# Two register sets on TensorE, and degree sums added by transfers

**Profile.** One profiled execution on the slowest core, in us unless ns is written; L12 is line 12 of the kernel. 1 busy time (PEld: TensorE's weight loads), 2 busy tenths in 40 slices (PEclk: granted clock), 3 DMA queues, 4 the chain that ended last, 5 costly groups with the idle time before them and its releaser, 6 DMA issues.

```text
span 3295.4 us, 47687 instructions
## 1 busy us (share of the span) xinstructions
PE 2162.1 (66%) x12603; PEld 1217.0 (37%) x12659; DVE 2205.1 (67%) x3520; ACT 847.0 (26%) x1397; POOL 1638.9 (50%) x1455
## 2 busy tenths in 40 slices
PE   0488888887959799994962444434566565528563
PEld 0233333333434455553551111111456511118563
DVE  8999888887368700255043444445987699979777
ACT  0099433331001300022000111111344322206342
POOL 7400133331077777777005777777877777710000
PEclk9799999999989999997975555665569999955897
DMA  2000011112435344301905433335358633530453
GB/s 72 0 0 0 25 50 50 50 50 80 150 81 171 81 97 101 56 1 27 194 19 108 116 113 112 112 112 109 87 176 273 219 112 111 100 33 0 141 178 91
DMA packets 195115, 301.52 MB, mean 91 GB/s; under 512 B 120540, under 2 KB 133818, under 8 KB 194922
## 3 DMA queue, kind: packets, MB, share of 16 engines
q1 hardware_dynamic: 138986, 175.88, 17.0%
q0 software_dynamic: 40512, 62.87, 10.6%
q10 hardware_dynamic: 15552, 61.94, 6.1%
HBM read 191.65 MB, written 88.01 MB: 85 GB/s over the span
## 4 chain that ended last, share of the span: by engine, by line
PE 38%; POOL 19%; issue 16%; DVE 14%; DMA 6%; ACT 5%; ACTq 1%; DVEq 0%; SPq 0%; POOLq 0%; PEldq 0%
POOL arena L1294 19%; PE PS L536 13%; PE PS L680 9%; PE PS L865 6%; DMA arena<-T_att,idx 5%; ACT arena L512 4%; PE PS L962 3%; PE PS L474 2%; PE PS L949 1%; DVE arena L1185 1%; DVE arena L372 1%; DVE arena L558 1%; DVE arena L488 1%; PE PS L1231 1%; DVE arena L557 1%
## 5 line engine op out<-in xcount | busy, mean ns | idle before, releaser
L1294 POOL DMA_INDIRECT arena<-T_att,idx x864 | 846.7, 980 | 314.4 <-issue 230.0
L536 PE MATMUL PS<-arena 128*128 128x400 f16 (+2 forms) x4320 | 753.5, 319 | 244.9 <-issue 140.1
L1129 DVE TENSOR_REDUCE arena<-PS 128x1024 f32 (+1 forms) x432 | 502.1, 1211 | 319.0 <-PE PS L1096 319.0
L536 PEld LDWEIGHTS PS<-arena 128*128 128x128 f16 (+2 forms) x4320 | 445.2, 135 | 544.6 <-issue 353.2
L1467 POOL DMA_INDIRECT order<-arena x400 | 504.5, 1261 | 249.9 <-issue 249.9
L1096 PE MATMUL PS<-arena,pick 128*128 128x512 bf16 x812 | 312.5, 484 | 159.0 <-DVE arena L1129 145.8
L680 PE MATMUL PS<-arena 128*128 128x512 f16 (+1 forms) x1575 | 318.5, 361 | 88.6 <-issue 75.2
L557 DVE TENSOR_SCALAR arena<-arena 128x512 f16<-128x512 f16 x448 | 278.2, 621 | 62.0 <-PE PS L536 60.8
L1085 PE MATMUL PS<-ident_b,score_buf 128*32 128x128 bf16 x864 | 90.0, 267 | 305.4 <-ACT score_buf L1058 296.0
L614 POOL TENSOR_TENSOR rdeg<-rdeg,arena 128x1600 f32<-128x1600 f32 x48 | 154.2, 3214 | 265.3 <-ACT arena L598 265.3
L680 PEld LDWEIGHTS PS<-arena 128*128 128x128 bf16 x1575 | 148.0, 99 | 255.1 <-issue 103.9
(11 more groups left out here) (259 smaller groups left out, 2895.9 us busy)
## 6 DMA issues: line engine op xcount, KB each, us to landing
spill<-arena SPq DMA_DIRECT2D x108, 560.0 KB
arena<-spill ACTq DMA_DIRECT2D x108, 560.0 KB, 3.7
arena<-A SPq DMA_DIRECT2D x50, 800.0 KB, 4.5
A<-arena SPq DMA_DIRECT2D x50, 400.0 KB, 2.4
arena<-A SPq DMA_DIRECT2D x50, 400.0 KB, 3.2
arena<-T_att,idx POOLq DMA_INDIRECT x864
order<-arena POOLq DMA_INDIRECT x400
T_att<-h SPq DMA_DIRECT2D x2, 1600.0 KB, 12.4
```

The costliest lines, as they stand in the source:

```text
L536: return t.matmul(where, lhsT, rhs, start=False, stop=True, skip_group_check=True)
L1129: v.tensor_reduce(cmax[d][:, u:u + 2, bass.ds(i * SLOTS + half * GROUP + q // 2 * QUAD, QUAD)], PS[:, u * BANK:(u + 2) * BANK].rearrange(" ...
L1294: p.indirect_dma_start(out=ring1[:, b, j, :], out_offset=None, in_=T_att[d][:, :], in_offset=bass.IndirectOffsetOnAxis(ap=idx[:, d, k:k + ...
```

**Timings so far.**

| what | value |
|---|---|
| profiled execution, its own time | 3297.27 us |
| its span in the trace | 3295.4 us |
| granted clock of TensorE, mean of the span | 0.834 |
| TensorE (matmuls) busy | 2162.1 us, 66% |
| VectorE busy | 2205.1 us, 67% |
| GpSimd busy | 1638.9 us, 50% |
| ScalarE busy | 847.0 us, 26% |
| a strip's transfer to A, 400 KB, issue to landing (median of 50) | 2.4 us |
| the build, from first to last one-hot matmul and its copy | 361.7 to 800 us |
| granted clock of TensorE from 438 to 800 us | 1.00 |

**Task.**

```python
def _L0_gnn_ref(x, W_lin, W_agg, edge_index):
    row, col = (edge_index[0], edge_index[1])
    summed = jax.ops.segment_sum(x[row], col, num_segments=num_nodes)
    count = jax.ops.segment_sum(jnp.ones((row.shape[0],), x.dtype), col, num_segments=num_nodes)[:, None]
    agg = summed / jnp.maximum(count, 1.0)
    out = agg @ W_agg.T + x @ W_lin.T
    ...
h = jnp.maximum(_layernorm(x, axis=-1), 0.0)
x = x + _L0_gnn_ref(h, L0_gnn_W_lin, L0_gnn_W_agg, edge_index)
...                      # L1, L2: the same neighbours; L3: attention over the edges
```

**Modification.** TensorE's loop runs half as many times, over two turns each. Two sets of eight registers take the table entries: the set of the next turn is loaded before the chunks of the present one. GpSimd clears the running sum once, and then issues for each cell a transfer that reads the float16 strip and adds it to the float32 sum as it writes. Each strip has a semaphore of its own for that, and whoever waited for GpSimd's count waits for these.

```diff
-        cell_counted, dst_summed, dst_read = sem("cell_counted"), sem("dst_summed"), sem("dst_read")
+        dst_summed, dst_read = sem("dst_summed"), sem("dst_read")
+        cell_added = [sem(f"cell_added{s}") for s in range(RING_A)]
...
-            with t.Fori(0, CH[1] // RING_D) as g:
-                turn = load_row(t, cell_turn[:, bass.ds(g * RING_D, RING_D)], 1, BQ * BANK * (BANDS - 1) + CELLS)
+            def turns(regs, g):
+                t.load(regs, tabs[:, bass.ds(g * RING_D, RING_D)])
+
+            def chunks(regs, g):
                 for j in range(RING_D):
-                    t.wait_ge(slot_free, turn[j] & 63)
+                    turn = t.snap(regs[j], min_val=1, max_val=BQ * BANK * (BANDS - 1) + CELLS)
+                    t.wait_ge(slot_free, turn & 63)
                     t.wait_ge(dst_ready, g * RING_D + j + 1)
                     for b in range(BQ):
-                        last = add_to(t, PS[:, bass.ds((turn[j] & (BQ * BANK)) + b * BANK, QW)],
+                        last = add_to(t, PS[:, bass.ds((turn & (BQ * BANK)) + b * BANK, QW)],
                                       oh_s[j][:, b * P:(b + 1) * P], oh_d[j])
                     last.then_inc(chunk_done, 1)
+
+            here, after = ([t.alloc_register(f"turn{n}_{j}") for j in range(RING_D)] for n in range(2))
+            turns(here, 0)
+            with t.Fori(0, CH[1] // RING_D // 2) as i:
+                turns(after, 2 * i + 1)
+                chunks(here, 2 * i)
+                turns(here, 2 * i + 2)
+                chunks(after, 2 * i + 1)
...
-                    a.wait_ge(cell_counted, c - RING_A + 1)
+                    a.wait_ge(cell_added[c % RING_A], 16 * (c // RING_A))
...
             p.wait_ge(lo_ready, 1)
+            pool_link(p.memset(dst_sum, 0.0))
             for c in range(CELLS):
                 at = dst_sum[:, c % BANDS * BW:(c % BANDS + 1) * BW]
                 p.wait_ge(cell_out, c + 1)
-                if c < BANDS:
-                    p.tensor_copy(at, stage[c % RING_A]).then_inc(cell_counted, 1)
-                else:
-                    p.wait_ge(cell_counted, c - BANDS + 1)
-                    p.tensor_tensor(at, at, stage[c % RING_A], ALU.add).then_inc(cell_counted, 1)
+                if c >= BANDS:
+                    before = c - BANDS
+                    p.wait_ge(cell_added[before % RING_A], 16 * (before // RING_A + 1))
+                p.dma_start(out=at, in_=stage[c % RING_A], accum_op=ALU.add).then_inc(cell_added[c % RING_A], 16)
+
+        def all_added(eng):
+            for s in range(RING_A):
+                eng.wait_ge(cell_added[s], 16 * len(range(s, CELLS, RING_A)))
...
             if m == 0:
-                t.wait_ge(cell_counted, CELLS)
+                all_added(t)
...
-            v.wait_ge(cell_counted, CELLS)
+            all_added(v)
...
-            a.wait_ge(cell_counted, CELLS)
+            all_added(a)
```

**Predicted.** The prediction took TensorE's turns to bound the build, VectorE close behind. Shrinking gaps of some 73 us, with 10 us kept for loop, clearing and last adds, gave 3299 - 63 = 3236 us, range 3220 to 3300.

**After the run.** Run time went up by 1.5%.

The change made the kernel slower: 3350.23 us (3346.18 to 3352.97, 7 runs) against 3299.32 us (3298.12 to 3302.22, 8 runs), a ratio of 1.015, 95% interval 1.0138 to 1.0161. The profiled execution has a span of 3346.2 us, 50.8 more than before.

The account below looks back on a forecast made before the run.

Parts of the forecast that it names:

- VectorE close behind: Build: VectorE needs 6.9 us in a turn with an add, hidden behind 7.74 us, not behind about 6.4.
- the 1.3 us between two turns: Build: TensorE's idle time per turn of eight chunks, read as the eight register loads that each turn begins with.
- 73: Build: 56 gaps of 1.3 us, some 73 us, shrink to what the loop itself costs.
- If a load lets TensorE go on until its registers are used: TensorE's build loop: condition under which loads issued a turn early shrink the gaps of some 73 us.
- I expected them to keep up: Build: an adding transfer takes at most several times a plain strip's 2.4 us, so it should not hold the ring.
- the 14 that I set against a transfer: Build: some 14 us for two cells, the time within which an adding transfer should finish.
- 10 us for the loop, clearing and the last adds: Build and its end: 10 us kept for loop cost, clearing the sums and last adds just ahead of the next stage.
- The side named as the strongest way to be slower: Build: loads still stop TensorE's queue, saving nothing; adding transfers stall strips 0.5 us each; 3324 us; chance of slower 0.13.
- the middle case: Build: loads still stop TensorE's queue, adding transfers keep up; about 3295 us; chance of the same time 0.15.

**Why the prediction was wrong.**

The main cause: in this stage the limit is TensorE's own queue, which takes its instructions one after another. The change put 448 register copies into it, and the loads that it meant to hide can't be hidden there; the adding transfers made these loads longer besides. With the copies of a turn (eight chunks, 32 matmuls) fused again, and all else as changed, the loss fell from 51 to 17 us, and the matmuls of most turns took 6.42 us again instead of 7.05. For other engines the queue waited less than 5 us in the whole build, before the change (4.7) and after it (2.9), counted as what its waiting instructions took beyond their usual step of 0.1 us.

- **Where the kernel is bound.** I said that TensorE's turns bound the build, with VectorE close behind. The first half held. VectorE never became the limit: with the adding transfers alone, and TensorE's loop as before, its comparisons went from 622 to 353 ns in the mean, and the turn from 7.78 to 8.11 us. How near it was is not shown, as no run made the turn shorter.
- **What the gap consists of.** I read the 1.3 us between two turns as register loads. The trace shows less: the load takes 0.59 us, 0.65 to the next instruction, the fused copies 0.2, and the register instructions at the head of the next chunk 0.4. The end of the loop takes 0.5 us more, but nearly all of that while the last matmuls run out. Even hidden loads would have given, by estimate, 56 x 0.65 = 36 us and not 73.
- **The step that failed: "If a load lets TensorE go on until its registers are used".** It does not. A second load of eight registers in mid-turn, which nothing in the loop reads, cost 38.5 us, 0.69 us for each of 56. With the two register sets alone, GpSimd adding as before, the gap stayed at 0.84 and 1.30 us by turns, and the kernel was 28 us slower. A load issued early only stands at another place in the same order.
- **The term that was missing.** I read the diff for the loads and passed over the register copy that it moved from the top of the turn into each chunk. The fused copy of eight took 0.208 us to the next instruction; a single one lasts 29 ns but takes 0.09 us of the step from chunk to chunk, so 448 of them add 40 us and the fused ones give 11.6 back.
- **The adding transfers.** I expected them to keep up, and they did: they land in 5.3 us in the median, and all that ScalarE, which needs the free strips, waited in the changed kernel's build (334.7 us) is put down to TensorE, none of it to a transfer. Two cells take 17.5 us (438.3 us for 50), and not the 14 that I set against a transfer; this changes nothing. What I did not see is that the transfers lengthen the loads. With the transfers alone the loads took 54.6 us together instead of 36.3, the longest 1797 ns, and the kernel was 27 us slower; with the register sets alone they took 36.9 us.
- **The small terms.** I kept 10 us for the loop, clearing and the last adds. The build began 3.4 us later, 2.7 of them because GpSimd's clearing of the sum holds up a comparison of VectorE while the edges are sorted; in the two runs without the clearing the build began within 0.6 us of its old time. In the changed kernel's timeline of GpSimd and of VectorE:

```profile
164.10 2.76 POOL L619 MEMSET rdeg<- 128x3200 f32 x1
```

```profile
164.01 2.98 DVE L487 TENSOR_SCALAR arena<-arena 125x448 f16<-125x448 f16 x1
...
167.07 0.32 DVE L487 TENSOR_SCALAR arena<-arena 125x448 f16<-125x448 f16 x1
```

  A comparison that takes 0.32 us took 2.98 beside the clearing of 2.76. The Trainium skill, page "SBUF — State Buffer", section "Who interferes with whom", says that a VectorE instruction in a two-port mode and GpSimd lock each other out for a whole instruction; the trace agrees in that the comparison stood for the whole clearing, and does not show in which mode it ran. At the other end, the first matmul of the next stage followed the build after 15.6 to 15.7 us in the three kernels with adding transfers, and after 13.4 to 13.7 in the three without: some 2.3 us more. That the last adding transfer, which runs beside the next stage's first reads of A, is the reason was not tested by itself.
- **The sum as measured.** Counted on TensorE's queue from each register instruction's start to the next one's, between the first and the last matmul of the build: single copies +39.4, fused copies -11.5, half of the branches -7.3, loads +17.1, all other register instructions +3.7. That is 41.4 us, as the build shows. With 3.4 and 2.3 us at its ends it is 47.1 us at the first matmul of the next stage. The remaining 4 us of the two spans I can't place; executions of the changed kernel differ by 7 us among themselves.
- **The side named as the strongest way to be slower.** It had the loads right, which "still stop TensorE's queue", but priced that at nothing, and let the transfers stall the strips. The strips did not stall; the loads did. In its conditions the middle case came true, loads that stop the queue and transfers that keep up. It was priced at 3295 us, 55 below the measured time, because it left out the single copies and the longer loads.

**What to carry to other kernels.**

Where an engine's gaps are put down to "issue" or to a releaser that had nearly always just finished, look at the instructions that the engine executes between its large ones: on TensorE here each took its place in one order, and moving a load earlier in that order hid nothing. Count what a rewrite adds per chunk before what it removes per turn: here 448 copies of 29 ns cost 40 us, more than all the loads had taken before. And price a transfer also by whose small reads it meets; 27 us were lost although no engine ever waited long for the adds themselves.

**What the runs showed of the hardware.**

- A load of eight registers from SBUF held TensorE's issue for 0.59 us, and for up to 1.8 us while adding transfers moved data. The Trainium skill, page "Runtime: NRT & Kernel Launch", section "Instruction fetch mechanics", puts a load at about 200 ns a register and calls loads round trips; the page speaks of loads from HBM. Eight registers took 592 ns here, 74 ns each, so the measurement differs on the figure. A round trip fits the trace: the next register instruction started 0.06 to 0.11 us after the load had ended, and never before.
- Plain transfers lengthened such a load too: under the transfers of strips to A it took 1.04 to 1.14 us in the kernel before. Why adding transfers lengthen it more was not separated.
- After several of the long loads TensorE's granted clock fell. Windows of the kernel with the adding transfers alone (length, busy us and count of PE, PEld, DVE, ACT, POOL, granted clock, share of the transfer engines, GB/s), two gaps and what followed:

```profile
509.55:511.40 1.85, 0.00 (x0) 0.00 (x0) 0.59 (x2) 0.00 (x0) 0.00 (x0) 1.00 0.57 145
511.46:513.46 2.00, 2.00 (x8) 1.01 (x9) 0.59 (x2) 0.00 (x0) 0.00 (x0) 0.62 0.00 0
...
526.80:529.20 2.40, 0.00 (x0) 0.00 (x0) 0.59 (x2) 0.00 (x0) 0.00 (x0) 0.96 0.80 203
529.24:531.20 1.96, 1.96 (x6) 0.96 (x7) 0.30 (x2) 0.00 (x0) 0.00 (x0) 0.50 0.00 0
```

  TensorE had stood for a load, and when it went on it was granted 1.2 GHz (0.50) for a part of the first of these stretches and for the whole of the second; such turns took 7.1 to 7.4 us instead of 6.4. It cost little: the next gap shrank, as at 569.58 us, where it was 0.33 us. The build of that kernel was 18.4 us longer, and its loads 18.3, which leaves next to nothing for the clock.
